# A graph network's edge pass for layer 1: the norms' roots on GpSimd instead of ScalarE

## The diff under test

In the edge pass of layer 1 alone, `_log` and `_rstd` on ScalarE become `_eps` (an addition) and `_rstd` (a power of -1/2) on GpSimd, for both norms. The readers on VectorE wait for GpSimd. The pass has a new entry in PLAN.

```diff
-        "1": (17.969, (0.917, 0.917, 3.256, 17.156, 7.626, 10.634, 20.484, 9.032, 15.069, 20.484, 27.548, 30.637, 33.159,
-        34.832, 23.722, 29.866, 26.787, 36.241, 36.241, 34.294, 38.979, 42.331, 47.062, 49.587,
-        51.989, 41.327, 42.861, 53.497, 44.530, 48.416, 48.416, 50.962, 61.427, 51.155, 56.537,
-        58.197, 62.265, 66.315, 66.949, 78.972, 72.641, 87.171, 19.017, 68.802, 84.745, 85.615), ()),
+        "1": (22.631, (3.877, 5.871, 9.751, 24.763, 11.387, 11.572, 30.872, 14.519, 18.428, 32.414, 37.500, 39.742, 41.886,
+        44.313, 32.966, 42.518, 37.024, 49.345, 51.982, 37.712, 55.644, 55.644, 60.444, 60.489,
+        63.183, 50.176, 52.843, 71.894, 57.504, 62.724, 70.358, 70.358, 82.520, 63.691, 70.094,
+        74.650, 79.310, 84.807, 92.064, 103.054, 91.624, 111.677, 9.820, 32.165, 32.165, 32.458), ()),
...
+def slot_norm_on_pool(tag, out, last=True, scaled_by="DVE"):
+
+    return [("ACT", tag), ("POOL", tag + "_eps"), ("POOL", tag + "_rstd")] + ([("DVE", tag + "_last")] if last else []) + [(scaled_by, out)]
...
-        "1": [("PE", "h1")] + slot_norm("sq2", "z1", False) + [("PE", "z1T"), ("ACT", "gelu1"), ("PE", "y1")] +
-             slot_norm("sq3", "x2", scaled_by="ACT") + [("ACT", "store")],
+        "1": [("PE", "h1")] + slot_norm_on_pool("sq2", "z1", False) + [("PE", "z1T"), ("ACT", "gelu1"), ("PE", "y1")] +
+             slot_norm_on_pool("sq3", "x2", scaled_by="ACT") + [("ACT", "store")],
...
+                squares, _, what = step.partition("_")
+                if what == "eps":
+                    pool.wait_ge(*g.ACT.done(u, i, squares))
+                    pool.tensor_tensor(g.variance[u][:, :], g.mean_square[u][:, :], c.eps[:, :], ALU.add).then_inc(g.pool_out[u], 1)
+                    return
+                if what == "rstd":
+                    pool.wait_ge(*g.POOL.done(u, i, squares + "_eps"))
+                    pool.tensor_tensor(g.raw[u][:, :], g.variance[u][:, :], c.minus_half[:, :], ALU.pow).then_inc(g.pool_out[u], 1)
+                    return
...
-                    v.wait_ge(*g.ACT.done(u, i, {"z0": "sq0", "z1": "sq2", "x4": "sq5"}[step] + "_rstd"))
+                    v.wait_ge(*rooted(u, i, {"z0": "sq0", "z1": "sq2", "x4": "sq5"}[step]))
...
-                    v.wait_ge(*g.ACT.done(u, i, step[:3] + "_rstd"))
+                    v.wait_ge(*rooted(u, i, step[:3]))
...
+            def rooted(u, i, tag):
+                return (g.POOL if layer == "1" else g.ACT).done(u, i, tag + "_rstd")
```

## The computation

```python
h = (x @ W).reshape(N, HEADS, HEAD_DIM)
e = leaky_relu(a_s[src] + a_d[dst], 0.2)
e_exp = exp(e - segment_max(e, dst)[dst])
alpha = e_exp / (segment_sum(e_exp, dst)[dst] + 1e-16)
out = segment_sum(h[src] * alpha[..., None], dst).reshape(N, 128) + bias
mu = out.mean(-1, keepdims=True)
var = ((out - mu) ** 2).mean(-1, keepdims=True)
out = (out - mu) * rsqrt(var + 1e-5) * gamma + beta
...
x = _layernorm(x + gelu(out))   # (y - mean) / sqrt(var + 1e-5)
```

## Where the time went without the edit

| | us |
|---|---|
| median of three runs | 4160.86 |
| the profiled execution's own time | 4160.05 |
| its span in the profile | 4158.3 |
| edge pass of layer 1, about 1858 to 2457 in the trace | 599.0 |
| PE busy in that stretch | 516.72 |
| DVE busy | 520.93 |
| ACT busy | 513.09 |
| POOL busy | 190.24 |
| 2100 to 2200 alone: PE, DVE, ACT, POOL busy | 91.65, 94.47, 92.19, 33.50 |
| granted clock of PE in 2100 to 2200 | 1.00 |

### Profiler output for the unedited kernel

The page is one execution under the profiler, slowest core; times in us unless marked ns, Lnnn a source line. Parts: engine busy times, 40 slices in busy tenths (PEclk is TensorE's granted clock), DMA queues, the critical chain, the costliest instruction groups (busy, mean ns, idle before and its releaser), DMA issues. The chain is left out here.

```text
span 4158.3 us, 73304 instructions
## 1 busy us (share of the span) xinstructions
PE 3530.7 (85%) x20190; PEld 2511.5 (60%) x20409; DVE 3610.8 (87%) x6794; ACT 2982.9 (72%) x9806; POOL 2353.3 (57%) x2304
## 2 busy tenths in 40 slices
PE   3999999999969999978999968888857777677776
PEld 2888888888846666655666645445434444355554
DVE  3899999999968898868999959999969999688886
ACT  2999999999958888867999955555536666344443
POOL 1577777777767777723333324444245653477776
PEclk9999999999979999989999989999979999899998
DMA  1455555555543433323444425555345554444442
GB/s 52 126 148 153 154 153 149 149 150 154 155 134 92 104 98 97 102 68 101 118 117 116 116 73 132 128 131 132 95 112 145 145 145 130 113 121 121 122 122 66
DMA packets 719106, 503.27 MB, mean 121 GB/s; under 512 B 141745, under 2 KB 621335, under 8 KB 718960
## 3 DMA queue, kind: packets, MB, share of 16 engines
q1 hardware_dynamic: 533072, 362.39, 31.9%
q0 software_dynamic: 56528, 81.64, 7.4%
q10 hardware_dynamic: 129360, 57.82, 5.0%
HBM read 304.28 MB, written 200.10 MB: 121 GB/s over the span
## 5 line engine op out<-in xcount | busy, mean ns | idle before, releaser
L1149 POOL DMA_INDIRECT slot_src_rows<-x,src_table_cols x392 | 410.9, 1048 | 529.7 <-PE psum L221 287.9
L627 ACT ACT_TABLE_LOAD x397 | 509.4, 1283 | 7.0
L232 ACT ACTIVATE node_z<-psum 128x128 f32<-128x128 f32 x1568 | 418.9, 324 | 25.6 <-PE psum L212 18.6
L1149 POOL DMA_INDIRECT slot2a_src_rows<-x,src_table_cols x196 | 243.3, 1241 | 332.1 <-PE psum L221 211.4
L1149 POOL DMA_INDIRECT slot2b_src_rows<-xl,src_table_cols x196 | 275.7, 1406 | 187.4 <-PE psum L221 140.8
L232 ACT ACTIVATION_READ_ACCUMULATOR node_z<-psum 128x1 f32 x1568 | 348.0, 227 | 0.0
L232 ACT ACTIVATE slot_logit<-psum 128x128 f32<-128x128 f32 x980 | 256.3, 281 | 67.9 <-PE psum L212 66.1
L1153 POOL DMA_INDIRECT slot_dst_rows<-in_x,dst_gather_cols x196 | 214.6, 1095 | 96.7 <-issue 50.6
L1174 POOL DMA_INDIRECT out_nodes<-slot_new,out_index x196 | 215.7, 1101 | 93.5 <-issue 58.5
L982 POOL DMA_INDIRECT node_gathered<-in_x,src_cols x196 | 236.9, 1209 | 47.1 <-issue 47.1
L212 PE MATMUL psum<-center,slot_t 128*128 128x128 f32 x1176 | 222.6, 294 | 28.9 <-ACT slot_t L226 20.0
(11 more groups left out here) (398 smaller groups left out, 12117.3 us busy)
## 6 DMA issues: line engine op xcount, KB each, us to landing
x<-node_x SPq DMA_DIRECT2D x294, 256.0 KB, 2.9
slot_neg<-neg SPq DMA_DIRECT2D x147, 256.0 KB, 4.7
node_xT<-in_x_T SPq DMA_DIRECT2D x98, 256.0 KB, 3.1
out_nodes<-node_x SPq DMA_DIRECT2D x98, 256.0 KB, 2.7
x<-slot_new ACTq DMA_DIRECT2D x98, 256.0 KB, 2.3
slot_keep<-keep SPq DMA_DIRECT2D x98, 256.0 KB, 4.3
slot_dst_rows<-x SPq DMA_DIRECT2D x98, 256.0 KB, 5.4
xl<-node_xl SPq DMA_DIRECT2D x98, 128.0 KB, 2.9
```

What stands on the lines that cost most here:

```text
L232: ins = act.activation(g.z[u][:, t, :], rows[:, t, :], ACT.Square, scale=float(D ** -0.5), accum_out=sums[u][:, t:t + 1])
L627: act.add_instruction(mybir.InstLoadActFuncSet(name=nc.get_next_instruction_name(), ins=[], outs=[], act_func_set_id=wanted[0]))
L1149: pool.indirect_dma_start(src_rows[u][:, t, 0:src_width], None, table, column(c.src_table_cols[order], u, i, t))\
```

## Expected

Layer 1's edge pass was taken as bound by a closed VectorE and ScalarE loop, its turn staying at 11.24 us. 4161 + 5 us for a late `z1` gave 4166 at most, taken as 4165, range 4143 to 4184.

## On the chip

Slower: a run takes 0.61% more time than it did.

The changed kernel takes 4185.21 us (median of 9 runs, 4181.07 to 4192.05) where the kernel before takes 4159.83 us (median of 10 runs). The ratio is 1.0061, with a 95% interval of 1.005 to 1.0071: about 25 us slower. The profiled execution has a span of 4186.1 us.

A forecast was written before the change was run, and what follows sets the result against it.

The forecast's parts named there:

- What ScalarE gives up is worth nothing: Layer 1's edge pass: removing 0.7 to 0.9 us a turn from ScalarE only lengthens its idle time before `x2`.
- Room of 0.6 us ahead of `z1`: Before the change, ScalarE had the root of `sq2` ready at 2103.76 and `z1` started at 2104.34.
- `z1` may come about 0.1 us late: Root of `sq2` takes 0.20 + 1.01 us on GpSimd against about 0.6 on ScalarE, using up the 0.6 us room.
- The 5 us that followed from it: Late `z1` reaches the loop through `rec` and `rs`: 0.1 us for 49 turns, 5 us in all.
- 4166 us at most: Forecast sum for the whole kernel, 4161 + 5 us, taken as 4165.
- What is added lies beside the loop: The roots' added time on GpSimd stands outside the VectorE and ScalarE loop; the turn was expected to stay 11.24 us.
- the strongest way to a slower kernel: Root 0.5 us late each turn; `z1`, `rec`, `rs` follow; 49 turns give 4185 us; slower by over 0.3%: chance 0.24.

## Review

### Why the prediction was wrong

The prediction was 4165 us, within 4143 to 4184, and no change. The kernel took 4185.21 us, 0.6% more than before and just above that range. The main cause is that the root of the first norm is ready later when GpSimd takes it: `z1`, VectorE's scaling by that root, starts 1.71 us after the squares are summed, where it started after 1.10 us before, with the root then ready earlier still. That lengthens the turn from 11.28 to 11.72 us. With the new order of work kept and only the roots put back on ScalarE the kernel took 4162.52 us (1.0004 of before); with the old order and the roots on GpSimd it took 4193.08 us.

**What ScalarE gives up is worth nothing: right, as far as the runs show.** The prediction read a closed loop from the denominator scan to `last` on VectorE and from `x2` to the exponential on ScalarE, with the logarithms standing ahead of an idle time. ScalarE's idle time before `x2`, 0.75 us before, went up to 0.9 to 0.98, and no kernel with the roots on GpSimd had a shorter turn than 11.28 us. Two table loads a turn stayed. Two details were off. ScalarE gave up 0.55 us a turn (10.41 to 9.86 busy) and not 0.7 to 0.9. And the new order doesn't quite keep the half from the denominator scan to `last`: it takes 4.48 us in place of 4.37, since VectorE's `sv` now comes after ScalarE's exponential `exps`, which was moved behind the squares `sq2`.

**Room of 0.6 us ahead of `z1`: right.** Before, the root was ready at 2103.76 and `z1` started at 2104.34.

**"`z1` may come about 0.1 us late": this step failed.** It priced GpSimd at 0.20 + 1.01 us, median durations from the node pass, against 0.6 us on ScalarE and 0.6 us of room. In place of 1.21 us the way from the end of the squares to `z1` took 1.65 us in the turn read in the timeline. The addition took 0.45 us there (up to 0.59 in others), since it can't end before VectorE's `num` scan, whose two operands both lie in SBUF; with one of them moved to PSUM it took 0.19 us inside a scan of the same length. The rest is 0.08 us ahead of the addition, 0.08 us ahead of the power and 0.03 us ahead of `z1`, which the sum had left out. The prediction took the median of a line whose maximum was 462 ns: in the node pass 91 of 196 additions had taken over 0.21 us too, 89 of them beside a VectorE product of two SBUF tiles. In this pass the `num` scan ran beside 48 of the 49 additions for the first norm.

**The 5 us that followed from it: mis-sized.** Up to the last denominator scan the pass took 19.4 us more instead of 5, and its drain 4.2 us instead of 1 or 2. The sum also left its own 1 or 2 us for the drain out of "4166 us at most".

**"What is added lies beside the loop": wrong.** The added time closes loops of its own. In the changed kernel one leads from `z1` through VectorE's scan `dst`, TensorE's `l` and `h1` and ScalarE's squares `sq2` to the root and back to `z1`. A second one leads from `z1` through VectorE's reciprocal `rec`, its spreading `rs` to full width on ScalarE, the exponential, the denominator scan and the `num` scan, which holds GpSimd, back to the root; both are 11.68 us long in the turn read above, with nothing idle on them but waits for each other. The prediction named the first half of the second loop, as the strongest way to a slower kernel, with 0.5 us a turn and 4185 us; it didn't give it the likeliest place because it held the delay to be 0.1 us. That this is the measured time to a microsecond is partly luck: the turns grew by 0.44 us and the drain made up the rest, the loop through TensorE and the hold weren't in it, and the root didn't wait behind gathers. Nor does it hang on `rs` standing ahead of the source copy alone: with the old order, where it stands behind, `rs` waited 0.58 us a turn. Putting the source copy ahead of `rs` again gave 4174.58 us, leaving out the addition (the power reads the mean squares) gave 4174.05 us, both together 4167.59 us, 1.0006 of before: each edit gives back about 11 us, and together they give back nearly all. The turn then is 11.37 us, and nearly all of the 0.09 us that it is above the old one was there too with the new order and the roots on ScalarE (11.36 us).

What the hold by the scan costs alone, in time, was not isolated. An estimate from the changed kernel's own timeline: with 0.20 us for the addition in place of 0.45 the first loop is 11.68 - 0.25 = 11.43 us long, so somewhat more than half of the 0.44 us that the turn grew would be the hold, and the rest the plain latency on GpSimd. The run that took the hold away made VectorE wait 0.36 us a turn for another product, and its 4186.76 us don't tell.

### What to carry to other kernels

Work taken from an engine helps only on that engine's part of the loop that closes last; so find the loop first, and then ask on which side of its waits the removed work stands. Price the work at its new place as a whole path, from the producer's end to the consumer's start, with the gap at each change of engine, and not as the sum of its busy times; and compare it with the room that the consumer has. A duration on GpSimd is only as good as the neighbours on VectorE it was measured beside: look for scans and other operations with two SBUF operands that will run when the small operation comes, and read the longest duration on a line beside its median.

### What the hardware showed

**A VectorE scan with two SBUF operands holds a GpSimd operation that reads SBUF.** Of 98 additions of [128, 4] 95 started inside a scan and ended within 0.02 us of its end, 0.19 to 0.59 us long in the steady turns; 73 of them were longer than the 0.20 us of an addition by itself. A power of 1.01 us begun inside the scan took up to 1.40 us and ended 0.80 to 0.84 us after it. With the second operand of the scan in PSUM the addition took 0.19 us inside it. The Trainium skill, page "SBUF — State Buffer", section "Who interferes with whom", has it as a rule: a VectorE instruction with two SBUF inputs contends with a GpSimd instruction that reads SBUF, and whoever is second blocks until the first is done. The traces agree on who holds whom, and also for a VectorE product that is no scan: in the node pass 89 additions begun beside a product of two SBUF tiles ended 0.06 us after it. They differ on how long, and the measurement decides. An addition that takes 0.20 us by itself ended with the scan, and a power of 1.01 us ended 0.80 to 0.84 us after it; both are about 0.2 us sooner than if they had begun at the scan's end. Whether a first part of the operation runs during the hold, or the hold ends before the end that is recorded for the scan, no run tells.

**The hold isn't seen as idle time.** It lies inside the GpSimd operation's own duration, and the list of waits has no entry that names VectorE as a cause. What gives it away is that short operations of one size have several durations (0.20, 0.26, 0.45, 0.52, 0.59 us) and end when something on another engine ends.

**Turns alternate.** In the changed kernel the distances between denominator scans go 11.75, 11.69, 11.75, 11.68 us, and with the source copy ahead of `rs` they go 11.30, 11.75, 11.30, 11.69 us. Why they do was not looked into. One turn read in a timeline is not the mean; count over many.
